# AdaLN adapter plus int4 feed-forward on one core: a finer-grained head and one more stacked contraction step

### Which function is being tuned?

```python
# x: (8, 256, 1024) f32; W: (1024, 1024); lora_As: (32, 1024, 16); lora_Bs: (32, 16, 1024)
base = einsum('bti,oi->bto', x, W) + b
lora_h = einsum('bti,bir->btr', x, lora_As[adapter_mapping])
c = base + 2.0 * einsum('btr,bro->bto', lora_h, lora_Bs[adapter_mapping])
# gate, up: int4 codes (2752, 512) with a scale and a zero for each group of 64; down: (1024, 1376)
g = einsum('bsh,ih->bsi', c, dequantize(gate_Wq, gate_scale, gate_zero))
u = einsum('bsh,ih->bsi', c, dequantize(up_Wq, up_scale, up_zero))
return x + einsum('bsi,hi->bsh', silu(g) * u, dequantize(down_Wq, down_scale, down_zero))
```

### Which lines change?

At the head, the first k tile of x comes in two halves of 256 tokens; the two DMAs of the first slices of W are started by ACT instead of SP; the first k tile of W is rounded by DVE instead of ACT; TensorE's first high by high products are done per token half; the second chunk (k tiles 2 and 3) goes part by part (all high by high, then high by low, then low by high), each part behind its own wait; the adapters' products of the first three chunks all stand behind chunk 2; the zero matmuls are 10 instead of 12. In the down stage, S4's half k tile is stacked as A12's is: DVE forms its weights in both partition halves with two subtractions instead of one, and the high by low matmul falls away. The last output tile is evicted by one DVE operation instead of two; its two stores by SP and ACT remain.

```diff
--- before.py
+++ after.py
@@ -29,7 +29,7 @@
 SCRATCH = 1024
 KB = 1024
 BASE = 1152
-WARM_UP = 12
+WARM_UP = 10
 
 
 B11, T1, T2, B21, T3, B22, T4 = range(7)
@@ -119,7 +119,7 @@
 def stacked(t):
 
     run, kp = STEP[t]
-    return run // HALVES == D_A12 and kp == PAIRS
+    return run // HALVES in (D_A12, D_S4) and kp == PAIRS
 
 
 def split_at(w):
@@ -244,7 +244,7 @@
         own_in = sem("own_in")
         k_in = [sem(f"k_in{t}") for t in range(LAND)]
         xr_in = sem("xr_in")
-        first_in, numbers_in = [sem(f"first_in{t}") for t in range(2)], sem("numbers_in")
+        first_in, numbers_in = [sem(f"first_in{t}") for t in range(3)], sem("numbers_in")
         a_in, b_in, bias_in = sem("a_in"), sem("b_in"), sem("bias_in")
         h_out = [sem(f"h_out{i}") for i in range(4)]
         t_out = [sem(f"t_out{i}") for i in range(4)]
@@ -257,7 +257,7 @@
         x_hi, u_hi, a_hi, b_hi = sem("x_hi"), sem("u_hi"), sem("a_hi"), sem("b_hi")
         lh_hi, c_hi, t_hi, late_hi = sem("lh_hi"), sem("c_hi"), sem("t_hi"), sem("late_hi")
         o_hi = sem("o_hi")
-        first_hi, first_lo = sem("first_hi"), sem("first_lo")
+        first_hi, first_w, first_lo = sem("first_hi"), sem("first_w"), sem("first_lo")
         k_hi, wd_hi = sem("k_hi"), sem("wd_hi")
         saved, seeded = sem("saved"), sem("seeded")
         seed_b, seed_c, e_copied = sem("seed_b"), sem("seed_c"), sem("e_copied")
         h_sum, wd_sum, e_added = sem("h_sum"), sem("wd_sum"), sem("e_added")
         unpacked, centered, scaled = sem("unpacked"), sem("centered"), sem("scaled")
         d_unpacked, d_centered, d_scaled = sem("d_unpacked"), sem("d_centered"), sem("d_scaled")
@@ -436,10 +437,9 @@
 
                 sp.dma_start(w_raw(c), w_first[c, :, :]).then_inc(w_in[w_stage(c)], 16)
 
-            def load_first(k, x_done, w_done):
-
-                sp.dma_start(x_raw(0, 0)[:, k * NT:(k + 1) * NT], xT[0, :, k * NT:(k + 1) * NT]).then_inc(x_done, 16)
-                sp.dma_start(w_raw(0)[:, k * NT:(k + 1) * NT], w_first[0, :, k * NT:(k + 1) * NT]).then_inc(w_done, 16)
+            def load_first(q0, q1, done):
+
+                sp.dma_start(x_raw(0, 0)[:, q0:q1], xT[0, :, q0:q1]).then_inc(done, 16)
 
             def load_a(h, n):
                 for b in range(2):
@@ -505,8 +505,9 @@
             adapters = [None, None]
             for h in range(HALVES):
                 if h == 0:
-                    load_first(0, *first_in)
-                    load_first(1, x_in[0], w_in[0])
+                    load_first(0, BT, first_in[0])
+                    load_first(BT, NT, first_in[2])
+                    load_first(NT, D, x_in[0])
                     sp.dma_start(numbers[:, :], idx).then_inc(numbers_in, 16)
                     for c in range(1, AHEAD):
                         load_x(0, 0, c)
@@ -675,6 +676,9 @@
 
         @block.scalar
         def _(act):
+
+            for k, done in ((0, first_in[1]), (1, w_in[0])):
+                act.dma_start(w_raw(0)[:, k * NT:(k + 1) * NT], w_first[0, :, k * NT:(k + 1) * NT]).then_inc(done, 16)
             act.wait_ge(zeroed, 2)
             act.activation(unused[0:1, :], f(lh[0:1, 0:1]), ACT.Silu).then_inc(set_loaded, 1)
             act.wait_ge(set_loaded, 1)
@@ -690,11 +694,9 @@
             def round_first():
 
                 act.wait_ge(first_in[0], 16)
-                copy(x_part(0, 0)[0][:, 0:NT], x_raw(0, 0)[:, 0:NT], first_hi)
-                act.wait_ge(first_in[1], 16)
-                (some, one), (raw_some, raw_one) = slices(0, 0, 0, 1), raw_slices(0, 0, 1)
-                act.activation(some, raw_some, ACT.Copy)
-                copy(one, raw_one[:, 0], first_hi)
+                copy(x_part(0, 0)[0][:, 0:BT], x_raw(0, 0)[:, 0:BT], first_hi)
+                act.wait_ge(first_in[2], 16)
+                copy(x_part(0, 0)[0][:, BT:NT], x_raw(0, 0)[:, BT:NT], first_hi)
 
             def round_second():
 
@@ -1081,7 +1083,7 @@
                     store_out(evicts_in(run))
 
             (mh, n), h = outcome(7)
-            act.wait_ge(evicted, 8 * 4 + 1)
+            act.wait_ge(evicted, 8 * 4)
             q = (mh * 4 + 3) * NT + BT
             act.dma_start(out[h * 2 + n, :, q:q + BT], outgo[:, 3, BT:NT]).then_inc(end_out[4], 16)
 
@@ -1097,12 +1099,16 @@
                 low(rest, x_raw(n, c), high, x_lo)
 
             def low_first():
-                dve.wait_ge(first_hi, 1)
-                high, rest = x_part(0, 0)
-                low(rest[:, 0:NT], x_raw(0, 0)[:, 0:NT], high[:, 0:NT], first_lo)
-                dve.wait_ge(first_hi, 2)
+
                 (high, high_one), (some, one), (raw_some, raw_one) = (slices(0, 0, 0, 1), slices(1, 0, 0, 1),
                                                                       raw_slices(0, 0, 1))
+                dve.wait_ge(first_in[1], 16)
+                dve.tensor_copy(high, raw_some)
+                dve.tensor_copy(high_one, raw_one[:, 0]).then_inc(first_w, 1)
+                dve.wait_ge(first_hi, 2)
+                x_high, rest = x_part(0, 0)
+                low(rest[:, 0:NT], x_raw(0, 0)[:, 0:NT], x_high[:, 0:NT], first_lo)
+                dve.wait_ge(first_w, 1)
                 dve.tensor_tensor(some, raw_some, f(high), ALU.subtract)
                 low(one, raw_one[:, 0], high_one, first_lo)
 
@@ -1414,6 +1420,13 @@
                 elif o == D_S2:
                     dve.wait_ge(wd_lo, D_S1 * KP + kp + 1)
                     dve.tensor_tensor(a21, a21, a11, ALU.subtract).then_inc(wd_sum, 1)
+                elif o == D_S4 and kp == PAIRS:
+
+                    dve.wait_ge(wd_sum, KP + kp + 1)
+                    dve.tensor_tensor(a12[LASTM:P, :], a12[0:LASTM, :], a21[0:LASTM, :], ALU.subtract)\
+                        .then_inc(s4_doubled, 1)
+                    dve.wait_ge(s4_doubled, 1)
+                    dve.tensor_tensor(a12[0:LASTM, :], a12[0:LASTM, :], a21[0:LASTM, :], ALU.subtract).then_inc(wd_sum, 1)
                 elif o == D_S4:
                     dve.wait_ge(wd_sum, KP + kp + 1)
                     dve.tensor_tensor(a12, a12, a21, ALU.subtract).then_inc(wd_sum, 1)
@@ -1635,14 +1648,11 @@
                     evict(evicts_in(run), kp)
                 if kp == KP - 1 and evicts_in(run + 1) in (2, 3, 4, 5):
                     add_e(evicts_in(run + 1))
-
             for m in range(4):
                 dve.wait_ge(xr_in, 8 * 16)
                 dve.wait_ge(end_mm, m + 1)
-                for b in range(1 if m < 3 else 2):
-                    cols = slice(0, NT) if m < 3 else slice(b * BT, (b + 1) * BT)
-                    dve.tensor_tensor(outgo[:, m, cols], outgo[:, m, cols], ps[:, DOWN_BANKS[1][m], cols], ALU.add)\
-                        .then_inc(evicted, 1)
+                dve.tensor_tensor(outgo[:, m, :], outgo[:, m, :], ps[:, DOWN_BANKS[1][m], :], ALU.add)\
+                    .then_inc(evicted, 1)
 
 
         @block.tensor
@@ -1671,12 +1681,12 @@
                     i = pe.matmul(o, wl, xh, start=False, stop=False)
                 return i
 
-            def ahead_part(u, k, part):
+            def ahead_part(u, k, part, cols=slice(0, NT)):
 
                 wh, wl = (ring(unit_slot(0, u), part, k * P, (k + 1) * P) for part in range(2))
-                xh, xl = (t[:, k * NT:(k + 1) * NT] for t in x_part(0, 0))
-                pe.matmul(ps[:, cond_bank(0, u), :], (wh, wh, wl)[part], (xh, xl, xh)[part],
-                          start=(k == 0 and part == 0), stop=False)
+                xh, xl = (t[:, (k % 2) * NT:(k % 2 + 1) * NT][:, cols] for t in x_part(0, k // 2))
+                pe.matmul(ps[:, cond_bank(0, u), cols], (wh, wh, wl)[part], (xh, xl, xh)[part],
+                          start=(k == 0 and part == 0 and cols.start == 0), stop=False)
 
             def lora_out(h, u, n):
                 m = TILES[n][u % KT]
@@ -1713,13 +1723,22 @@
                     if h == 0 and n == 0:
 
 
-                        for k in range(2):
-                            done = ((first_hi, 2), (first_lo, 1), (first_lo, 2)) if k == 0 else ((u_hi, 1), (x_lo, 1), (u_lo, 1))
-                            for part, (of, count) in enumerate(done):
-                                pe.wait_ge(of, count)
-                                for m in AHEAD_END:
-                                    ahead_part(m, k, part)
-                        for c in range(1, 4):
+                        pe.wait_ge(first_w, 1)
+                        for b in range(2):
+                            pe.wait_ge(first_hi, b + 1)
+                            for m in AHEAD_END:
+                                ahead_part(m, 0, 0, slice(b * BT, (b + 1) * BT))
+                        for ks, done in (((0,), (None, (first_lo, 1), (first_lo, 2))),
+                                         ((1,), ((u_hi, 1), (x_lo, 1), (u_lo, 1))),
+                                         ((2, 3), ((u_hi, 2), (x_lo, 2), (u_lo, 2)))):
+                            for part, stage in enumerate(done):
```

(16 more changed lines are left out.)

### Where does the old version spend its time?

One profiled execution on the slowest core, in us unless ns is written; L12 is line 12 of the kernel. 1 busy time (PEld: TensorE's weight loads), 2 busy tenths in 40 slices (PEclk: granted clock), 3 DMA queues, 4 the chain that ended last, 5 costly groups with the idle time before them and its releaser, 6 DMA issues.

```text
span 1449.4 us, 17005 instructions
## 1 busy us (share of the span) xinstructions
PE 1442.9 (100%) x6436; PEld 1195.6 (82%) x6436; DVE 1111.4 (77%) x1341; ACT 538.0 (37%) x796; POOL 3.2 (0%) x7
## 2 busy tenths in 40 slices
PE   9999999999999999999999999999999999999999
PEld 7888888888888888888888888888888888888887
DVE  5879998888888367799988888887889964455543
ACT  5434333333333253344333333332343344434421
POOL 0000000000000000000000000000000000000000
PEclk9999999999999999999999999999999999999999
DMA  8320222222222555203222222233574553335553
GB/s 275 110 88 22 95 95 95 90 85 95 95 86 77 163 194 150 87 2 115 95 82 93 95 95 77 77 124 111 193 256 139 177 175 100 96 95 157 185 181 125
DMA packets 75316, 171.92 MB, mean 119 GB/s; under 512 B 8962, under 2 KB 10242, under 8 KB 74210
## 3 DMA queue, kind: packets, MB, share of 16 engines
q1 hardware_dynamic: 50898, 122.97, 27.4%
q10 hardware_dynamic: 24336, 47.85, 9.0%
HBM read 122.03 MB, written 48.76 MB: 118 GB/s over the span
## 4 chain that ended last, share of the span: by engine, by line
PE 99%; DMA 0%; SPq 0%; DVE 0%; ACT 0%; issue 0%; DVEq 0%
PE ps L1705 19%; PE ps L1707 19%; PE ps L1706 19%; PE ps L1835 10%; PE ps L1838 10%; PE ps L1837 9%; PE ps L1669 4%; PE ps L1670 4%; PE ps L1671 4%; PE ps L1684 1%; PE ps L1660 1%; PE ps L1661 1%; DMA raw<-w_first 0%; DVE Wr L1122 0%; SPq L442 0%; ACT Wr L711 0%
## 5 line engine op out<-in xcount | busy, mean ns | idle before, releaser
L1706 PE MATMUL ps<-T,Wr 128*128 128x512 f32 x1208 | 470.0, 389 | 0.0
L1705 PE MATMUL ps<-T,Wr 128*128 128x512 f32 x1208 | 470.0, 389 | 0.0
L1707 PE MATMUL ps<-T,Wr 128*128 128x512 f32 x1208 | 469.9, 389 | 0.0
L1707 PEld LDWEIGHTS ps<-T,Wr 128*128 128x128 f32 x1208 | 226.7, 188 | 47.3
L1706 PEld LDWEIGHTS ps<-T,Wr 128*128 128x128 f32 x1208 | 226.7, 188 | 47.0
L1705 PEld LDWEIGHTS ps<-T,Wr 128*128 128x128 f32 x1208 | 226.7, 188 | 46.8
L683 ACT ACTIVATE Wr<-buf 128x1024 fp32r<-128x1024 f32 (+1 forms) x157 | 159.3, 1019 | 222.8 <-PE ps L1707 170.3
L1835 PE MATMUL ps<-Wr,T 128*128 128x512 f32 x616 | 239.6, 389 | 0.0
L1838 PE MATMUL ps<-Wr,T 128*128 128x512 f32 x616 | 239.6, 389 | 0.0
L1837 PE MATMUL ps<-Wr,T 128*128 128x512 f32 x608 | 236.5, 389 | 0.0
L1092 DVE TENSOR_TENSOR Wr<-land,Wr 128x512 fp32r<-128x512 f32 x154 | 105.9, 689 | 141.8 <-ACT Wr L683 141.6
(11 more groups left out here) (120 smaller groups left out, 1198.7 us busy)
## 6 DMA issues: line engine op xcount, KB each, us to landing
land<-hsp SPq DMA_DIRECT2D x154, 256.0 KB, 2.8
raw<-guq SPq DMA_DIRECT2D x44, 512.0 KB, 3.9
hsp<-t2f ACTq DMA_DIRECT2D x88, 256.0 KB, 3.1
hsp<-zz ACTq DMA_DIRECT2D x66, 256.0 KB, 2.7
sz<-gusz SPq DMA_DIRECT2D x44, 256.0 KB, 4.3
zz<-wT SPq DMA_DIRECT2D x17, 512.0 KB, 3.7
outgo<-xT SPq DMA_DIRECT2D x8, 1024.0 KB, 5.0
outT<-outgo ACTq DMA_DIRECT2D x14, 512.0 KB, 3.7
```

The source lines that it names most:

```text
L1705: pe.matmul(o, wh, th, start=(first and k == 0), stop=False, skip_group_check=True)
L1706: pe.matmul(o, wh, tl, start=False, stop=False, skip_group_check=True)
L1707: i = pe.matmul(o, wl, th, start=False, stop=(k == MB - 1), skip_group_check=True)
```

### How long did it take before?

| | |
|---|---|
| time, median of 3 (lowest to highest) | 1449.12 us (1449.08 to 1449.87) |
| profiled execution's own time | 1451.18 us |
| its span in the trace | 1449.4 us |
| PE busy | 1442.9 us (100%), 6436 matmuls |
| PE weight loads busy | 1195.6 us (82%) |
| DVE busy | 1111.4 us (77%) |
| ACT busy | 538.0 us (37%) |
| chain that ended last | PE 99% |
| DMA | 171.92 MB, mean 119 GB/s |

### What did the forecast say?

The prediction took the kernel as bound by TensorE nearly everywhere; 3.1 us from the head, 1.8 from S4 and 0.1 from the single last eviction sum to 5.0 us, so 1444.1 us, range 1442.4 to 1446.3.

### Faster or slower?

About level: a run takes 0.25% less time than it did.

| | before | after |
|---|---|---|
| time, median of 13 | 1449.86 us (1448.95 to 1450.56) | 1446.13 us (1445.38 to 1446.70) |
| ratio, 95% interval | | 0.9975, 0.9967 to 0.9982 |
| profiled execution's own time, span | 1451.18 us, 1449.4 us | 1446.26 us, 1444.5 us |
| PE matmul records, busy | 6436, 1442.9 us | 6430, 1439.7 us |
| DVE busy, instructions | 1111.4 us, 1341 | 1112.6 us, 1343 |

The kernel became faster by 3.7 us (1449.86 to 1446.13). The base that the forecast started from, 1449.12 us, was a median of 3 executions; the 13 give 1449.86 us, 0.7 us more. In the two traces the spans differ by 4.9 us, more than the medians.

What follows compares the result with a forecast made beforehand.

Steps and rivals of the forecast that it cites:

- TensorE's stream sets the time: Whole kernel after the head: TensorE shows no wait, so time falls by what leaves its stream and its head's losses.
- 1.8 was forecast: Down stage: eight high by low matmuls fewer at 0.23 us each, 1.8 us saved.
- The fall of the clock: Head, behind the wait for W's low part: about 1.7 us lost to half clock, expected to vanish with a short gap.
- 3.1 us for the head: Head: the second chunk ends near 17.3 us instead of 20.40, 3.1 us gained.
- the 1445.8 us given for a clock that still falls behind the shorter wait: Head: if only the clock still falls behind the shorter gap, the time is 1445.8 us; no chance of its own given.
- A start at 5.25 us: Head: with two zero matmuls fewer, the first real product starts at about 5.25 us instead of 5.70.
- The halved first products at a cost of 0.3 us: Head: the halved first matmuls pay twice for their weight loads, costing 0.3 us.
- A remaining wait of 0.7 us: Head, before the second chunk: a gap of some 0.7 us instead of 1.8 us.
- The forecast end of the second chunk, 17.3 us: Head: the second chunk's products end near 17.3 us, where they ended at 20.40 us before.
- Loads 0.4 us sooner: Head: the high parts, done at 11.76 us before, come perhaps 0.4 us sooner as two queues issue the loads.
- The adapters' products only move: Head: the adapters' products only change place; no gain or cost was counted for them.
- The last eviction gives back 0.1 us: End of the kernel: evicting the last output tile in one operation gives back perhaps 0.1 us.

Runs made afterwards that it cites:

- the old end: The changed kernel with the last output tile evicted in two operations again, against the kernel before: median 1445.76 us against 1449.79, ratio 0.9971.

### Why the time fell by 3.7 us, and what the prediction got wrong

**The main cause.** Two of the edits make the gain. Taking the second chunk's products part by part, so that TensorE waits for the high part of W's second slices and not for the low part, with the adapters' first products moved behind chunk 2, took 1.7 us off alone (1448.03 us against 1449.75 us): the wait before the second chunk fell from 1.30 to 0.45 us, and the chunk started at 11.77 instead of 13.05 us. Leaving out eight matmuls by stacking S4's half k tile took 2.0 us off alone (1447.78 us). A kernel with these two and nothing else took 1446.39 us against 1449.79 us, a ratio of 0.9976 where the full change has 0.9975. The rest about cancels: with the old end in both, the other edits of the head (loads begun on two queues, halved first products, W rounded by DVE, ten zero matmuls) are worth 0.6 us (1446.39 against 1445.76 us, where each ratio's interval is wider than that), and the single last eviction costs 0.3 us in its one trace (3.89 us from the start of the last matmul to the end, against 3.57 us with the two-part eviction put back).

**TensorE's stream sets the time: right.** The prediction took every matmul less and every wait less in the head as saved. From the adapters' output products to the last matmul, three traces without the stacking have 1405.1 to 1405.2 us and one 1404.9, four with it 1403.1 to 1403.3 us: 1.9 us where 1.8 was forecast, with no new wait and DVE's extra subtraction off the path.

**The fall of the clock was charged to the typical execution: wrong, and the main reason why the gain was 3.7 us and not 5.0.** The time came 2.0 us above the 1444.1 us forecast: 1.3 us of that is the smaller gain, and 0.7 us is the base, a median of 3 executions that lay 0.7 us under that of 13. The trace of before had a 1.79 us wait and then half clock for some 3.4 us, at 0.50 of full speed, which is 1.2 GHz instead of 2.4: 1.7 us lost. The prediction counted these 1.7 us within its 3.1 us for the head and took them off the median of 1449.12 us. But the profiled execution had taken 1451.18 us, 2.1 us more than that median, and was thus not a typical one. Traced again, the unchanged kernel had a wait of 1.30 us, full clock behind it, and a span of 1447.7 instead of 1449.4 us. Only 5 of 64 further executions of it list a clock below 1.000, with 1450.87 us or more. Against a full-clock trace of before, the head of the changed kernel is 1.5 us ahead (the adapters' output products start at 37.40 us instead of 38.89), not 3.1. Trace against trace the forecast sum of 5.0 us was met (1451.18 to 1446.26 us is 4.9); it was taken off the wrong base. Between two traces at full clock, of executions of 1449.49 and 1446.26 us, it is 3.2 us: 1.5 in the head, 2.0 in the rest of TensorE's work, 0.3 lost at the end. The other end of the same reading was right: with the wait gone, no execution of the changed kernel lists a clock under 1.000, and its highest time of 13 is 1446.70 us. The measured 1446.13 us lies only 0.2 us under the top of the range, 1446.3 us, and close to the 1445.8 us given for a clock that still falls behind the shorter wait; no trace of the changed kernel shows that fall, so this closeness is chance.

**A start at 5.25 us: wrong, without harm.** Two zero matmuls fewer were to save 0.46 us at full clock. The ten took 4.63 us and the first product started at 5.75 us. They ran at half rate to their end: a zero matmul lasts 628 ns there in the median and they start 427 ns apart, where full-rate ones of the same size last 389 and start 227 ns apart. When the rate rises differs from run to run: twelve zeros took 4.39, 4.54, 4.61, 4.96, 5.46 and 5.49 us in six traces. The Trainium skill, page "TensorE: Matmul & The Clock Gate", section "Part 1: The HAM clock gate", says that the number of matmuls at half rate at the start differs between runs of one kernel; these traces agree: the zeros that last 628 ns or so are from 5 to 11 of the twelve. So ten zeros do not start the work sooner than twelve at their best (5.70 us), but they avoid the starts at 6.60 us: at half rate throughout they let the work start at 5.75 us in both of their traces. Once the wait before the second chunk was gone, such a late start counted: the kernel with the two edits and twelve zeros started at 6.61 us and reached the adapters' output products at 37.66 us, against 5.75 us and 37.40 or 37.35 us with the full head. Of the 0.9 us only 0.3 arrive, as the products that start early still run at half rate. That ten zeros carry this 0.3 us, rather than the loads, is read from these traces and was not tried alone.

**The halved first products at a cost of 0.3 us: wrong.** At full clock they start 0.12 us apart, so eight need 0.96 us where four whole ones need 0.91: the halving costs under 0.1 us. In the trace of the full change they cost 0.7 us all the same, 1.57 us for the eight, because six of them ran at half rate (0.21 us apart), which the prediction did not reckon with.

**A remaining wait of 0.7 us: wrong, to the good side.** In the trace of the full change there was none, first of all because the high part of W's second slices was done at 10.59 us, 0.8 us sooner than even the hoped-for 11.36, and TensorE came to the second chunk at 11.87 us. With the two-part eviction put back, the high part was done only at 11.61 us and TensorE lost under 0.2 us to it (starts 0.385 us apart, where 0.227 is usual). **The forecast end of the second chunk, 17.3 us, was met by luck (seen 17.31 us):** a start 0.5 us late and first products 0.4 us slower than forecast stand against the wait of 0.7 us that did not come.

**Loads 0.4 us sooner: not reliable, and not needed.** The second slices of W were ready to be rounded at 9.43 us in one trace of the changed loads and at 10.35 and 10.46 us in two others, and at 10.43 to 10.67 us in the five with the old loads. The two traces of the full head start the adapters' output products at 37.40 and 37.35 us all the same.

**The adapters' products only move: so it is, but the move is needed.** They wait for the low part of the adapters' A, which is done at 19.00 us in the trace with the new order and the old loads, while the second chunk is through at 17.38 us. Right behind it, as in the kernel before, they would have made TensorE wait some 1.6 us (an estimate from these times; it was not run). By the same reckoning it is 1.3 and 2.1 us in two other traces with the new order and nothing in that of the full change, where A came at 17.19 us. With the old order that wait was 0.3 us with S4 alone stacked and 0.6 us with the loads alone changed.

**The last eviction gives back 0.1 us: wrong in sign.** It costs 0.3 us in its one trace; the medians with and without it differ by 0.4 us in the same direction, within their noise. One 512-column eviction (0.69 us) is hardly shorter than two of 256 columns (0.75 us together), and it lets both stores go only at its end; issued together, they land in 2.0 and 2.2 us, staggered in 1.8 to 1.9 us. The Trainium skill, page "DMA: Bandwidth & Descriptors", section "Anatomy of one DMA — SWDGE (gpsimd) path", splits a DMA's time in a fixed part of about 2.0 us and one for the bytes. The stores of this kernel go by other queues (SP and ACT); their 1.8 to 2.2 us for 128 KB, and 2.0 to 2.1 us for 256 KB in the same views, agree that most of the time does not go with the bytes.

### What carries over to other kernels?

Before durations of one trace are taken off a median, set the traced execution's own time beside that median: if it is above, something in the trace (here half clock behind a wait, 1.7 us) is not in the typical execution, and is not there to be won. Where an operand comes in a high and a low part, order the first products so that those that need only the high part come first; that covered the low part's rounding and took 1.7 us off, with the adapters' products moved out of the way, where all the changes of the loads, the roundings and the zeros added 0.6 us to it. Products that are moved ahead in time can run into the next operand that is not yet there (here the adapters' A): look up when it is done before the order is changed. At the end of this kernel an eviction in two pieces with the first store already under way beat one piece by 0.3 us in the traces, though both take nearly the same time on the engine.

### What was not expected of the hardware?

- The clock behind a wait of TensorE: it fell to half behind a wait of 1.79 us in one trace, and stayed full behind waits of 1.30 and 1.53 us in two others of nearly the same head.
- The granted clock of the profile reads 1.00 over the zero matmuls at the very start, although they last 628 ns in the median there and 389 ns later. The duration of a matmul is the better witness in that stretch.
- Twelve identical zero matmuls at the start took between 4.39 and 5.49 us, as the rate rose from half to full at different times; halved products behind ten zeros still ran at half rate, 0.21 instead of 0.12 us apart.
- The same loads in the same order landed up to 1 us apart (W's second slices rounded from 9.43, 10.35 or 10.46 us), in a stretch where the DMA engines' share is about 1.
- Two 128 KB stores issued at the same time from SP and ACT took 2.0 and 2.2 us in one trace, staggered by 0.3 us 1.8 to 1.9 us in seven.
